# Masks of the narrow max tiles written by TensorE in an attention and FFN kernel

## Chip, cores and metric

The kernel runs on one core of one Trainium2 chip. The metric is the device time of one execution in microseconds (us); the median of the runs counts.

## What is computed

Eight batches of 1024 tokens with 256 features pass through one block: an adaptive layer norm, causal attention with 16 heads of width 16 over low-rank projections, a gated residual, a second layer norm, a two-matmul FFN without a nonlinearity between (a separate set of weights for each batch), and a gated residual. The part that matters here:

```python
scores = jnp.einsum('bqhd,bkhd->bhqk', Q, K) / math.sqrt(D_K)
causal = jnp.tril(jnp.ones((Sx, Sx), dtype=bool))
scores = jnp.where(causal, scores, -jnp.inf)
attn = jax.nn.softmax(scores, axis=-1)
out = jnp.einsum('bhqk,bkhd->bqhd', attn, V).reshape(Bx, Sx, N_HEADS * D_K)
```

The outputs and the precise form of the norm, the gates and the FFN are not touched by the change.

## The kernel before

A softmax needs the largest score of each row, and the kernel computes the scores twice. The first time ("max tiles", queries on the partitions) gives the row maxima; the second time ("score tiles", keys on the partitions) the maxima are already subtracted through three extra rows of the operand `qs`, so that ScalarE only takes the exponential.

Heads are handled in 4 groups of 4 for each batch, 32 groups in all. A group has 38 max tiles, numbered n = 0 to 37. A tile belongs to 128 queries and fills one bank of PSUM with up to 512 columns: one head with 512 or 384 keys, two heads with 256, or four heads with 128. The last tile over the keys of a query block holds the diagonal, where the upper triangle of the last 128 x 128 block has to be masked. Diagonal are: tile 0 and tile 15 (four heads x 128), tiles 1, 2, 20, 21 (two heads x 256), and eight tiles each of 384 and 512 columns.

`max_tile` (TensorE) writes the scores of a tile, line 1329. `maximum` (VectorE) takes the largest of each row. For a diagonal tile it does so head by head with one instruction that adds the mask from `mask_qk`, writes the sum back and accumulates the maximum (line 969, followed by a read of the accumulator). Otherwise one plain reduction takes all heads of the tile (line 973). The very first group (b = 0, g = 0) is different: there TensorE writes the mask into the last 128 columns of each head first (line 1327, identity times `mask_qk`, 128 columns of bf16), adds the scores on top, and VectorE always uses the plain reduction.

The work of a batch is laid out in 48 slots, 12 for each group, one for each step of (half of the queries, block of 128 keys). In a slot TensorE does, in this order: two score tiles (lines 1344 and 1346) with a max tile behind each, the weighted sum of the slot before (line 1362), a further max tile or two, a side task (projections: lines 1251, 1256 and 1260; transpositions; w2 times w1: line 1277; attention output: 1298; FFN: 1303), and the remaining max tiles. A score tile waits for ScalarE's exponential (line 864) of the slot before. The max tiles of a group run ahead of its scores by about one group; three slots before a group begins, a side task `max_t` transposes its row maxima (line 1264), VectorE makes three rows of them (lines 989 to 996), and SP's queue moves these into `qs` by DMA; the first score tile of the group (slots 0, 12, 24, 36) waits for them.

Max tiles and side tasks share a ring of three PSUM banks (`sm`): each waits until what lay in the bank three places before has been taken, by VectorE or ScalarE (`leave_ring`). Each engine does its instructions in program order.

Which max tiles go into which slot is planned at build time: `price` holds a price for each tile, `columns(slot)` the room in each slot, and the tiles of a group are spread so that the running sum of prices follows the running sum of room. In `price`, a diagonal tile of `nh` heads and width `w` costs `nh * (w + 110)`, another `nh * w + 110`.

In the batch that starts at 553.2 us of the trace, as read from TensorE's time line, slot 1 begins at 556.71 us, slot 3 at 569.67, slot 9 at 584.85, slot 10 at 587.64, slot 12 at 592.35, slot 21 at 626.28, slot 22 at 628.92, slot 26 at 642.81, slot 27 at 646.91, slot 28 at 649.58, slot 30 at 658.38, slot 33 at 668.38, slot 45 at 708.02, slot 46 at 710.57 and slot 47 at 714.16. In the plan of before the tiles of four heads x 128 and of two heads x 256 stand in slots 1, 2 (tiles 15, 20, 21), 9, 10 (0, 1, 2), 15, 16, 21, 22, 26, 28, 33, 34, 37 to 39, 45 and 46.

Of the kernel before, what the change touches and what calls it, by code (L numbers as in the profile page):

```python
# [26 lines left out]
P = 128  # L27
# [9 lines left out]
def build(nc, x, W_dq, W_uq, W_dkv, W_uk, W_uv, W_o, W1, b1, W2, b2, c, wmod, out,  # L37
# [20 lines left out]
    max_tiles = []  # L58
    for qb in range(T):
        for k0 in range(0, (qb + 1) * P, NQ):  # L60
            w = min(NQ, (qb + 1) * P - k0)
# [96 lines left out]

    price = [nh * (w + 110) if diagonal else nh * w + 110 for _, _, nh, _, w, diagonal in max_tiles]


    VECTOR_SLOTS = [(1000, (2, 3, 4, 5)), (700, (4, 6, 8, 25)), (1300, (40, 41))]
# [57 lines left out]
    with ExitStack() as ctx:  # L222
# [135 lines left out]
        def max_bank(b, g, n):  # L358
            return sm[:, n % 2 if b == 0 and g == 0 else ring_place["max", b, g, n] % RING, :]

        def leave_ring(eng, item):

            place = ring_place[item]
            if place >= RING:
                before = ring_order[place - RING]
                if before[0] == "max":
                    eng.wait_ge(s["max_taken"], (before[1] * G + before[2]) * NMAX + before[3] + 1)
                else:
                    eng.wait_ge(*taken(phase_of[before[1]], before[2]))
            else:  # L370
                eng.wait_ge(s["max_taken"], NMAX)
                eng.wait_ge(*taken(prologue, UPS[1][-1]))
# [518 lines left out]
        def _(dve):  # L891
# [64 lines left out]
            def maximum(b, g, n):  # L956
                qb, h0, nh, k0, w, diagonal = max_tiles[n]
                dve.wait_ge(s["max_scores"], b * G * NMAX + g * NMAX + n + 1)
                diagonal = diagonal and (b > 0 or g > 0)
                if diagonal:  # L960

                    nc.vector.nop(nofuse=True)
                bank = max_bank(b, g, n)
                dst = (mx[:, g % 2, h0:h0 + nh, qb] if k0 == 0 else mx2[:, g % 2, h0:h0 + nh, qb - QB])
                if diagonal:

                    for j in range(nh):
                        scores = bank[:, j * w:(j + 1) * w]
                        last = nc.vector.tensor_tensor_reduce(  # L969
                            out=scores, in0=scores, in1=mask_qk[:, NQ - w:NQ], scale=1.0, scalar=LOWEST,  # L970
                            op0=ALU.add, op1=ALU.max, accum_out=dst[:, j:j + 1])
                else:
                    last = nc.vector.tensor_reduce(dst, bank[:, 0:nh * w].rearrange("p (h k) -> p h k", h=nh), AX,  # L973
                                                   ALU.max)
                last.then_inc(s["max_taken"], 1)
                if n == NMAX - 1:

                    dve.wait_ge(s["max_taken"], (b * G + g + 1) * NMAX)
                    nc.vector.tensor_tensor(mx[:, g % 2, :, QB:T], mx[:, g % 2, :, QB:T], mx2[:, g % 2, :, :], ALU.max)\
                      .then_inc(s["m_final"], 1)  # L980
# [159 lines left out]
            def iteration(b, phase, pre, post):  # L1140
                for slot in range(NSL):

                    maxima = [m for m in maxima_of(slot) if m[0] < G or pre]
                    for m in maxima[:before_tasks(maxima)]:
                        maximum(b, *m)
                    for kind, task in slot_tasks[slot]:
                        if kind == "att" or (kind == "pre" and pre) or (kind == "post" and post):

                            task_out(phase, b, task, b if task[0] == "max_t" else b - 1)
                    for m in maxima[before_tasks(maxima):]:  # L1150
                        maximum(b, *m)
                    if pre:
                        ln1(b + 1, slot)
                    if post:
                        post_work(b - 1, phase, slot)
                    if slot in (40, 41):
                        sum_bias(b, slot - 40)
                    if not pre and slot in (30, 42, 43):
                        invert_piece((30, 42, 43).index(slot))
# [14 lines left out]
            for n in range(NMAX):  # L1174
                maximum(0, 0, n)
# [9 lines left out]
        def _(pe):  # L1185
# [121 lines left out]
            def max_tile(b, g, n):  # L1307
                qb, h0, nh, k0, w, diagonal = max_tiles[n]
                if b == 0 and g == 0:
                    if n == 0:  # L1310
                        pe.wait_ge(first_loaded[0], 192)
                    elif qb == QB and k0 == 0 and h0 == 0:
                        pe.wait_ge(first_loaded[1], 192)
                elif n == 0:

                    pe.wait_ge(stack_loaded[g % G], (b + g // G) * 192 + 192)

                if b > 0 or g > 0:
                    leave_ring(pe, ("max", b, g, n))
                elif n > 1:  # L1320
                    pe.wait_ge(s["max_taken"], n - 1)
                bank = max_bank(b, g, n)
                for j in range(nh):
                    h = g % G * GH + h0 + j
                    masked = diagonal and b == 0 and g == 0
                    if masked:
                        mm(bank[:, (j + 1) * w - P:(j + 1) * w], ident_b[:], mask_qk[:, NQ - P:NQ], start=True, stop=False,
                           skip_group_check=True)
                    last = mm(bank[:, j * w:(j + 1) * w], qs[0:ROWS, h, qb * P:(qb + 1) * P],  # L1329
                              ks[0:ROWS, h, k0:k0 + w], start=not masked, stop=True, skip_group_check=masked)  # L1330
                last.then_inc(s["max_scores"], 1)
# [34 lines left out]
            def iteration(b, phase, pre, post):  # L1366
                for slot in range(NSL):
                    g, n = divmod(slot, NST)
                    m0, m1, m2, tasks, m3 = parts_of_slot(slot, pre, post)
                    if n == 0:  # L1370

                        pe.wait_ge(s["m_loaded"], b * G * 48 + (g + 1) * 48 + 96)
                    score_tile(b, slot, 0)
                    for m in m0:
                        max_tile(b, *m)
                    score_tile(b, slot, 1)
                    for m in m1:
                        max_tile(b, *m)
                    if slot > 0:
                        weigh(b, slot - 1)  # L1380
                    for m in m2:
                        max_tile(b, *m)
                    for kind, task in tasks:
                        batch = b if task[0] == "max_t" else b + {"pre": 1, "att": 0, "post": -1}[kind]
                        task_in(phase, b, task, batch)
                    for m in m3:
                        max_tile(b, *m)
                weigh(b, NSL - 1)
# [44 lines left out]
```

## Time and profile before

| what | value |
|---|---|
| median of 3 runs | 1385.11 us (1384.63 to 1387.7) |
| profiled execution, its own time | 1387.54 us |
| its span, first to last instruction | 1385.7 us |
| mean granted TensorE clock | 0.977 |
| TensorE (PE) busy | 1310.2 us, 95% |
| VectorE (DVE) busy | 1015.8 us, 73% |
| ScalarE (ACT) busy | 821.0 us, 59% |
| GpSimd (POOL) busy | 323.3 us, 23% |

Busy times are the union of an engine's instructions. Matmuls are pipelined: a record of one goes on after its last column has entered, so that the pitch from start to start, and not the length of a record, tells what one costs in a row. PE is the matmul, PEld the weight load that overlaps it. The six batches between 226.2 and 1207.5 us are alike (162.7 to 164.3 us each) and are called steady; the first begins at 74.2 us, the last ends with the kernel.

### The profile page before, as it was taken

How to read it: one execution, taken by the hardware profiler on the slowest of the kernel's cores; microseconds unless marked ns; L12 is line 12 of the kernel's file. 1: busy time of each engine (PE TensorE's matmuls, PEld its weight loads, DVE VectorE, ACT ScalarE, POOL GpSimd, SP SyncE). 2: the span in 40 equal slices, each digit the busy share in tenths (PEclk: the TensorE clock that was granted, in tenths of full speed). 3: DMA queues.
4: the chain of work that ended last, by engine and by line, in shares of the span. 5: the costliest groups of instructions: out<-in, count | busy, mean ns of one | idle time of the engine just before them, and what ended most of it. 6: DMA issues, size and time to landing. Idle time of an engine off the chain costs nothing.

```text
span 1385.7 us, 25020 instructions
## 1 busy us (share of the span) xinstructions
PE 1310.2 (95%) x8776; PEld 640.7 (46%) x8776; DVE 1015.8 (73%) x3141; ACT 821.0 (59%) x1226; POOL 323.3 (23%) x309
## 2 busy tenths in 40 slices
PE   6889989999999999999999999999999999999996
PEld 4234435443554445444554435544455444544455
DVE  4877777877787768867778768777688777868724
ACT  4147654757556576566566675475764666645760
POOL 1300600136001450026201360013600154010203
PEclk9689999999999999999999999999999999999999
DMA  4680586309662376605754085621966137551141
GB/s 118 146 138 32 103 161 134 96 31 169 143 123 59 77 140 137 139 32 113 149 149 114 9 168 127 156 65 51 164 129 136 46 85 147 117 114 32 19 126 43
DMA packets 100492, 146.80 MB, mean 106 GB/s; under 512 B 18067, under 2 KB 55635, under 8 KB 100367
## 3 DMA queue, kind: packets, MB, share of 16 engines
q1 hardware_dynamic: 100367, 145.20, 48.7%
q8 instruction: 70, 1.15, 0.4%
q14 instruction: 55, 0.45, 0.1%
HBM read 101.26 MB, written 34.62 MB: 98 GB/s over the span
## 4 chain that ended last, share of the span: by engine, by line
PE 68%; DVE 15%; ACT 5%; DMA 5%; issue 4%; SPq 2%; POOL 1%; ACTq 0%; DVEq 0%; POOLq 0%
PE u L1362 15%; PE sm L1329 15%; PE st L1346 12%; DVE sm L969 5%; PE sm L1256 4%; PE sm L1298 4%; PE sm L1303 4%; PE sm L1277 3%; DVE mx L973 3%; PE st L1344 3%; PE sm L1251 2%; PE sm L1245 2%; ACT xn L841 2%; DVE stats L936 2%; PE sm L1260 1%
## 5 line engine op out<-in xcount | busy, mean ns | idle before, releaser
L864 ACT ACTIVATE prob<-st 128x1024 f32<-128x1024 f32 (+3 forms) x768 | 584.8, 811 | 314.9 <-PE st L1346 311.8
L969 DVE CUSTOM_DVE_ANT_0 sm<-sm,mask_qk 128x128 f32<-128x128 f32 x992 | 465.3, 513 | 154.3 <-PE sm L1329 150.5
L1329 PE MATMUL sm<-ks,qs 96*128 96x512 bf16 (+3 forms) x1536 | 451.1, 337 | 17.8 <-DVE mx L969 6.2
L1346 PE MATMUL st<-qs,ks 99*128 99x512 bf16 (+3 forms) x1536 | 409.1, 329 | 1.8 <-ACT prob L864 1.1
L973 DVE TENSOR_REDUCE mx<-sm 128x1 f32<-128x512 f32 (+2 forms) x534 | 346.4, 683 | 59.1 <-PE sm L1329 56.4
L1362 PE MATMUL u<-prob,vs 128*32 128x512 f32 (+3 forms) x3072 | 328.2, 501 | 8.7 <-ACT us L852 8.3
L1329 PEld LDWEIGHTS sm<-ks,qs 96*128 96x128 bf16 x1536 | 140.5, 98 | 276.3 <-issue 71.1
L1344 PE MATMUL st<-mask_kq,ident_b 128*128 128x128 bf16 x1024 | 205.5, 221 | 13.8 <-DMA qs<-mrow 8.4
L1346 PEld LDWEIGHTS st<-qs,ks 99*128 99x128 bf16 x1536 | 148.6, 99 | 121.3 <-ACT prob L864 20.2
L695 POOL TENSOR_TENSOR rstd<-var,half 128x8 f32<-128x8 f32 x14 | 23.0, 1642 | 577.0 <-DVE var L953 577.0
L969 DVE DVE_READ_ACCUMULATOR2_ANT mx<- 128x1 f32 x992 | 137.9, 139 | 0.1
L393 POOL TENSOR_TENSOR up_r<-up_f,parts 128x512 f32<-128x512 f32 x60 | 69.5, 1159 | 279.7 <-ACT parts L820 278.3
L1344 PEld LDWEIGHTS st<-mask_kq,ident_b 128*128 128x128 bf16 x1024 | 100.0, 99 | 59.6 <-ACT prob L864 19.9
L1362 PEld LDWEIGHTS u<-prob,vs 128*32 128x32 f32 x3072 | 61.7, 108 | 124.7 <-issue 102.5
L1137 DVE TENSOR_TENSOR w<-sm,w 128x512 f32<-128x512 f32 x56 | 38.7, 692 | 58.3 <-PE sm L1303 33.1
L819 ACT ACTIVATE up_f<-sm 128x512 f32<-128x512 f32 x57 | 34.1, 599 | 64.9 <-PE sm L1256 63.4
L396 POOL TENSOR_TENSOR parts<-up_r,parts 128x512 bf16<-128x512 f32 x60 | 69.4, 1157 | 4.7
L394 POOL TENSOR_TENSOR parts<-up_f,parts 128x512 bf16<-128x512 f32 x60 | 69.5, 1158 | 0.0
L793 ACT ACTIVATE hT<-sm,mod_b 128x512 f32<-128x512 f32 x58 | 45.2, 779 | 28.6 <-PE sm L1245 27.5
L1298 PE MATMUL sm<-wo_g,uc 128*128 128x256 f32 x232 | 57.6, 392 | 4.5 <-DVE uc L1023 4.5
L703 POOL TENSOR_TENSOR uc<-uc,w 128x1024 f32<-128x1024 f32 x14 | 32.7, 2358 | 117.6 <-DMA w<-inv_scratch 117.6
L1303 PE MATMUL sm<-w,hT 128*128 128x256 f32 x232 | 55.6, 382 | 0.0
(144 smaller groups left out, 1016.2 us busy)
## 6 DMA issues: line engine op xcount, KB each, us to landing
qs<-parts_scratch SPq DMA_DIRECT2D x186, 128.0 KB, 4.7
ks<-parts_scratch SPq DMA_DIRECT2D x186, 128.0 KB, 7.3
parts_scratch<-parts SPq DMA_DIRECT2D x30, 768.0 KB, 4.0
w<-L_ffn_W_dram SPq DMA_DIRECT2D x16, 1024.0 KB, 5.4
uc<-us SPq DMA_DIRECT2D x124, 64.0 KB, 2.4
xa<-L_attn_x_dram SPq DMA_DIRECT2D x7, 1024.0 KB, 5.7
w<-L_attn_x_dram SPq DMA_DIRECT2D x7, 1024.0 KB, 5.9
w<-inv_scratch SPq DMA_DIRECT2D x14, 512.0 KB
```

The source lines that it names most:

```text
L393: ops.tensor_tensor(up_r[:], f, p[:, 0, :], ALU.subtract).then_inc(s["split_step"], 1)
L394: ops.tensor_tensor(p[:, 1, :], f, p[:, 0, :], ALU.subtract).then_inc(s["split_step"], 1)
L396: ops.tensor_tensor(p[:, 2, :], up_r[:], p[:, 1, :], ALU.subtract)\
L864: nc.scalar.activation(prob[:, n % 2, 2 * pair:2 * pair + 2, q0:NQ], st[:, pair, :, q0:NQ], ACT.Exp, scale=SCALE).then_inc(s["exped"], 1)
L969: last = nc.vector.tensor_tensor_reduce(out=scores, in0=scores, in1=mask_qk[:, NQ - w:NQ], scale=1.0, scalar=LOWEST, op0=ALU.add, op1=ALU. ...
L973: last = nc.vector.tensor_reduce(dst, bank[:, 0:nh * w].rearrange("p (h k) -> p h k", h=nh), AX, ALU.max)
L1298: last = mm(sc_[:, j * D:(j + 1) * D], uc[:, k, (2 * i + j) * P:(2 * i + j + 1) * P], wo_g[:, k, :], start=(k == 0), stop=(k == KD - 1))
L1303: last = mm(sc_[:, j * D:(j + 1) * D], hT[:, k, (2 * i + j) * P:(2 * i + j + 1) * P], w12[:, k, :], start=(k == 0), stop=(k == KD - 1))
L1329: last = mm(bank[:, j * w:(j + 1) * w], qs[0:ROWS, h, qb * P:(qb + 1) * P], ks[0:ROWS, h, k0:k0 + w], start=not masked, stop=True, skip_gr ...
L1344: mm(st[:, pair, j, q0:q0 + P], ident_b[:], mask_kq[:], start=True, stop=False, skip_group_check=True)
L1346: last = mm(st[:, pair, j, q0:NQ], ks[:, h, kb * P:(kb + 1) * P], qs[:, h, qh * NQ + q0:(qh + 1) * NQ], start=not diagonal, stop=True, ski ...
L1362: last = mm(u[j * VC:(j + 1) * VC, q0:NQ], vs[:, kb, g * GH + j, :], prob[:, n % 2, j, q0:NQ], start=(kb == 0), stop=(kb == (qh + 1) * QB ...
```

## The change

In the diagonal tiles of up to 256 columns (tiles 0, 1, 2, 15, 20, 21) of all groups, TensorE now writes the mask under the scores, as it does for all diagonal tiles in the first group, and VectorE takes the whole tile with one plain reduction. Diagonal tiles of 384 and 512 columns stay as they are. The prices of the tiles concerned follow the rule of plain tiles: 622 instead of 952 (four heads x 128) and instead of 732 (two heads x 256). The sum of a group's prices falls from 23712 to 22612, and the planner lays some tiles into a neighbouring slot: tile 24 from slot 4 to 3, tile 3 from 11 to 10, tile 5 from 12 to 11, tile 17 from 16 to 15, tile 22's followers in slots 40 to 42, tile 2 from slot 46 to 45, and others likewise, 20 of the 48 slots in all. The first group and the tiles' arithmetic are unchanged. Of the mask matmuls that are added, 64 fall into each steady batch, 72 into the first batch with what runs ahead of it, and 40 into the last.

```diff
-    price = [nh * (w + 110) if diagonal else nh * w + 110 for _, _, nh, _, w, diagonal in max_tiles]
+    price = [nh * (w + 110) if diagonal and w > 2 * P else nh * w + 110 for _, _, nh, _, w, diagonal in max_tiles]
...
             def maximum(b, g, n):
                 qb, h0, nh, k0, w, diagonal = max_tiles[n]
                 dve.wait_ge(s["max_scores"], b * G * NMAX + g * NMAX + n + 1)
-                diagonal = diagonal and (b > 0 or g > 0)
+                diagonal = diagonal and (b > 0 or g > 0) and w > 2 * P
...
                 for j in range(nh):
                     h = g % G * GH + h0 + j
-                    masked = diagonal and b == 0 and g == 0
+                    masked = diagonal and ((b == 0 and g == 0) or w <= 2 * P)
                     if masked:
                         mm(bank[:, (j + 1) * w - P:(j + 1) * w], ident_b[:], mask_qk[:, NQ - P:NQ], start=True, stop=False,
                            skip_group_check=True)
```

## Rows read from the trace of the kernel before

**Rows 1.** The page, parts 1 and 4: busy time, and the chain that ended last.
```profile
PE 1310.2 (95%) x8776; PEld 640.7 (46%) x8776; DVE 1015.8 (73%) x3141; ACT 821.0 (59%) x1226; POOL 323.3 (23%) x309
...
PE 68%; DVE 15%; ACT 5%; DMA 5%; issue 4%; SPq 2%; POOL 1%; ACTq 0%; DVEq 0%; POOLq 0%
```

**Rows 2.** Windows (PE, PEld, DVE, ACT, POOL busy, clock): a batch, slots 1-2, 28-29.
```profile
553.20:716.00 162.80, 158.21 (x1093) 77.99 (x1090) 124.43 (x392) 102.63 (x154) 41.38 (x38) 1.00 0.53 112
...
556.71:569.67 12.96, 12.96 (x81) 8.72 (x80) 7.85 (x26) 2.73 (x5) 0.00 (x0) 1.00 0.88 130
...
649.58:658.38 8.80, 7.18 (x40) 2.51 (x40) 4.88 (x14) 8.28 (x14) 8.41 (x8) 1.00 1.05 144
```

**Rows 3.** Waits of TensorE's matmuls over the six steady batches (total us, times, longest).
```profile
PE u L1362 <- ACT us L852: 7.0, 6, 1.2
...
PE sm L1256 <- DVE mx L969: 3.9, 6, 0.7
PE sm L1329 <- DVE mx L969: 2.4, 6, 0.4
...
PE sm L1260 <- DVE mx L969: 1.3, 6, 0.4
```

**Rows 4.** Time line of TensorE in the first group: tile 0, tile 1's first mask.
```profile
40.44 0.22 PE L1327 MATMUL sm<-mask_qk,ident_b 128*128 128x128 bf16 x1
40.49 0.22 PE L1329 MATMUL sm<-ks,qs 96*128 96x128 bf16 x1
...
40.90 0.22 PE L1327 MATMUL sm<-mask_qk,ident_b 128*128 128x128 bf16 x1
```

**Rows 5.** Lines by form: busy us, mean ns of one, idle time before.
```profile
L969 DVE CUSTOM_DVE_ANT_0 sm<-sm,mask_qk 128x256 f32<-128x256 f32 x248 | 99.4, 451 | 22.5 <-PE sm L1329 22.3 <-issue 0.2
...
L969 DVE CUSTOM_DVE_ANT_0 sm<-sm,mask_qk 128x128 f32<-128x128 f32 x248 | 64.7, 321 | 9.2 <-PE sm L1329 8.3
...
L1327 PEld LDWEIGHTS sm<-mask_qk,ident_b 128*128 128x128 bf16 x32 | 3.4, 108 | 10.8 <-DVE mx L973 10.5 <-issue 0.2
```

**Rows 6.** Time line of VectorE in slots 26 to 28: start us, us, instruction.
```profile
644.69 0.30 DVE L969 CUSTOM_DVE_ANT_0 sm<-sm,mask_qk 128x128 f32<-128x128 f32 x1
...
645.75 1.28 DVE L973 TENSOR_REDUCE mx<-sm 128x1 f32<-128x512 f32 x2
...
651.28 0.46 DVE L969 CUSTOM_DVE_ANT_0 sm<-sm,mask_qk 128x256 f32<-128x256 f32 x1
...
652.04 2.25 DVE L973 TENSOR_REDUCE mx<-sm 128x1 f32<-128x512 f32 x3
```

**Rows 7.** Lines by form of VectorE in the first group, 38 to 74.2 us.
```profile
L973 DVE TENSOR_REDUCE mx<-sm 128x2 f32<-128x512 f32 x4 | 2.8, 690 | 0.2
...
L973 DVE TENSOR_REDUCE mx<-sm 128x4 f32<-128x512 f32 x2 | 1.4, 692 | 1.6 <-PE sm L1329 1.6
```

**Rows 8.** Time line of TensorE in slot 26: the side task.
```profile
645.94 1.12 PE L1256 MATMUL sm<-cqT,wuq 128*128 128x512 f32 x2 [0.74 <-DVE mx L969]
```

**Rows 9.** Time line of TensorE in slot 9: tile 0 and the weight load of the next score.
```profile
585.31 0.39 PE L1329 MATMUL sm<-ks,qs 96*128 96x128 bf16 x4
...
585.75 0.10 PEld L1344 LDWEIGHTS st<-mask_kq,ident_b 128*128 128x128 bf16 x1 [0.23 <-ACT prob L864]
```

**Rows 10.** Time line of TensorE in slots 22 and 46: last tile, side task.
```profile
630.86 0.34 PE L1329 MATMUL sm<-ks,qs 96*128 96x384 bf16 x1
631.28 1.12 PE L1256 MATMUL sm<-cqT,wuk 128*128 128x512 f32 x2
...
712.51 0.34 PE L1329 MATMUL sm<-ks,qs 96*128 96x384 bf16 x1
713.02 1.13 PE L1260 MATMUL sm<-wuv,cqT 128*128 128x256 f32 x4 [0.17 <-DVE mx L969]
```

**Rows 11.** Waits in the first batch around slot 36, 188 to 200 us.
```profile
PE st L1344 <- DMA qs<-mrow: 4.9, 1, 4.9
```

## The prediction

> **What bounds the kernel now.** I read the totals of the page first. TensorE is busy 1310.2 of 1385.7 us, VectorE 1015.8, and the chain that ended last runs over TensorE for 68% and over VectorE for 15% [rows 1]. A busy share is an average, so next come the stretches. A steady batch takes 162.80 us with TensorE busy for 158.21 [rows 2]: there are six such batches, and TensorE has 4.6 us without a matmul in each. In slots 1 and 2 it is busy in all 12.96 us while VectorE needs 7.85; in slots 28 and 29 ScalarE is busy for 8.28 of 8.80 us and TensorE for 7.18 [rows 2]. So the bound changes from slot to slot, and the reader is to see that TensorE sets most of them. Third, the waits of TensorE over the six steady batches: behind VectorE 3.9, 2.4 and 1.3 us, together 7.6, or 1.3 a batch; behind ScalarE 7.0 at one place alone [rows 3]. A matmul's record holds some time after its columns have gone in, so the real loss at such a place is larger by up to 0.2 us; the time line shows that below. VectorE, then, is late at a few places, and these I look up one by one.
>
> **What the change removes and adds.** It touches 31 of the 32 groups of four heads (the first group already works in the new way). In each, 2 tiles of four heads x 128 and 4 tiles of two heads x 256 are concerned.
>
> TensorE gains 2 x 4 + 4 x 2 = 16 mask matmuls a group, 496 in all, 64 in a steady batch. The first group shows their price in the very form: from 40.44 to 40.90 us four masks and four scores of 128 columns go by, 8 matmuls in 0.46 us, 0.0575 each, and mask and score are 0.05 apart [rows 4]. That is at the full clock; the weight load of the mask takes 108 ns by its own row [rows 5], yet the pitch shows it hidden behind the matmul ahead. I take 0.0575 us, 0.23 for a 128 tile and 0.115 for a 256 tile. The bounds are 0.05 from the closest pair and 0.108 if no load were hidden. So the raw cost is 496 x 0.0575 = 28.5 us, 3.68 a steady batch; bounds 24.8 and 53.6.
>
> The Trainium skill has a rule that weighs harder here: "TensorE: Matmul & The Clock Gate", section "Back-to-back issue gap", puts a stream of weight load and 128-column matmul pairs at about 81 ns a matmul. By that the masks would be an estimated 40.2 us instead of 28.5. The pitch of 57.5 ns in the rows differs, and the measurement decides.
>
> VectorE loses 496 masked reductions with their accumulator reads and gains 186 plain ones over 512 elements. Their own rows say 321 and 451 ns for one head [rows 5], but they overlap with the reads, so I take pitches: in slot 26 four heads of 128 go from 644.69 to 645.75, 1.06 us; two heads of 256 from 651.28 to 652.04, 0.76 us [rows 6]. The plain reduction takes 692 ns over 4 x 128 and 690 over 2 x 256 [rows 7]; back to back two take 1.28 us, so the second adds 0.59 [rows 6]. Between 0.59 and 0.69 I take 0.64: a 128 tile saves 0.42 us, a 256 tile 0.12, a group 2 x 0.42 + 4 x 0.12 = 1.32, all 31 groups 41 us (bounds 32 and 50). Most of it falls where VectorE would wait for TensorE anyway.
>
> The planner's prices fall for these tiles (952 and 732 to 622), which moves some tiles by one slot. Tile 5 leaves slot 12, where TensorE first waits for the row maxima's DMA, and comes ahead of that wait; tile 2 comes ahead of the transposition of the maxima in slot 45, which delays that transposition by about 0.3 us. No DMA and no queue entry of SP or POOL is moved past another. A moved tile is one 384- or 512-column matmul or two of 256, 0.17 to 0.23 us by the pitch per column above. I book the net of the moves at zero but for tile 5, and 0.4 us a batch either way as their bound.
>
> **Where a steady batch hides or returns some of the 3.68 us.**
> Slot 26: the matmul of line 1256 starts at 645.94 after 0.74 us behind VectorE [rows 8], whose four heads of tile 15 begin at 644.69 [rows 6]. With one plain reduction they end at 645.38, so line 1256 can start at about 645.43; TensorE itself, ready at 645.20, would come with the mask at 645.43 too. So 0.23 of masks is hidden and 0.51 comes back: 0.74. It is kept, because ScalarE's string of work through slots 28 and 29 begins with this matmul's result.
> Slot 28: the 0.23 of tiles 20 and 21 lies under that string, in which ScalarE is busy 94% [rows 2]. Without that cover it would cost 0.23 a batch.
> Slot 9: the four scores of tile 0 begin at 585.31, the weights of the next score at 585.75 after 0.23 us of waiting for ScalarE [rows 9]. With masks the tile would take 8 x 0.0575 and end at 585.77. So 0.23 is hidden; with tile 5 moved I count 0.33.
> Slots 22 and 46: the last 384-column tile ahead of the side task starts at 630.86 and 712.51, the task at 631.28 and 713.02 [rows 10]. At 0.45 ns a column (0.0575 over 128) 384 columns take 0.17, so 0.25 and 0.34 us are lost on the bank that VectorE still holds for tile 2. VectorE comes to tile 2 after tiles 0 and 1 and the row maxima. It saves there what TensorE's delayed transposition takes from it, so line 1256 finds its bank when it comes: 0.59 of masks is absorbed, and nothing comes back.
> All else is uncovered: tiles 15, 20 and 21 in slots 1, 2, 15, 16 and 37 to 39, tiles 0 to 2 in slots 33 and 34, and what slots 21, 22, 45 and 46 have over.
> A steady batch so loses 3.68 - 0.74 - 0.23 - 0.33 - 0.59 = 1.8 us, six of them 10.8.
>
> The first batch has 72 of the 496 masks, 4.1 us, with the last 40, 2.3 us. The first has one wait of 4.9 us for the row maxima at slot 36 [rows 11], which takes up at least slots 33 and 34, 0.46, and slots 9, 22 and 46 as above; it hasn't the wait of slot 26. I put it at 1.6 and the last batch at 2.0, which is a choice and worth 1.5 us either way. The sum is 10.8 + 1.6 + 2.0 = +14.4 us. The profiled execution took 1387.54 us, of which 1385.7 are the span; 1387.54 + 14.4 = 1401.9. That execution lies 2.4 us above the median of the three, so the forecast stands at 1385.11 + 14.4 = 1399.5. Its own range, from the bounds of moves, first and last batch and half of what is hidden, is +7 to +22.
>
> **The rivals.**
> *Full price.* Nothing is hidden, as TensorE is the bound and its stalls move along with it. For it speaks 95% busy; against it the waits for ScalarE in slots 9 and 28, which masks can fill. +28.5, 1413.6. If weight loads also show between the scores of a busier stretch, it goes towards 0.108 us a mask and +53.6, 1438.7; the pitch in [rows 4] speaks against that. By the pair price of the Trainium skill ("TensorE: Matmul & The Clock Gate", "Back-to-back issue gap"), all else as in my sum, it would be an estimated 1411.
> *VectorE was the real bound (faster).* The three score banks tie TensorE to VectorE within three tiles, so time saved on VectorE may come back in every stretch in which both look busy, as slot 26 shows. If a share f of the 41 us comes back and the masks cost 28.5 (1 - f), it breaks even at f = 0.41, that is 17 us or 2.3 a batch. At f = 0.6 it is -13.2, 1371.9. Against it: the waits behind VectorE are 1.3 us a batch in all [rows 3], to which the drains of some four places add less than 1, and only those fed by small tiles are touched.
> *No change.* The 64 masks fall into the 4.6 us a batch in which TensorE has no matmul, or f is near 0.4: 1385. Against it: slots 1 and 2 have no such time.
> *Group change.* Row maxima come later, and TensorE waits for their DMA at slots 12, 24, 36 and 48: tiles 0 and 1 delay the transposition by up to 0.34, 0.67 with tile 2 in slot 45. At most 0.5 us for each of 31 groups, +15 on top, 1415. The point from which it decides is where the DMA lands after the end of the slot ahead; only slot 12 is near it.
>
> **Chances.** Forecast 0.62; full price or group change 0.13; no change 0.12; faster 0.13. A difference under 0.2%, 2.8 us, is about what a measurement of this kernel can't tell from none. So faster 0.13, same 0.12, slower 0.75. The time is that of the likeliest, 1399.5. The range goes down to 1386, just within no change, and up to 1414, the full price.
>
> **What would show it.** Right: in a steady batch TensorE's matmuls rise by 64 and the batch by 1 to 2.5 us; slots 1 and 2 together grow by 0.46; line 1256 in slot 26 waits less than 0.3 us; VectorE's busy time falls while its idle time behind scores grows. Wrong: slots 1 and 2 no longer than now, masks at a pitch over 70 ns, slot 26's gain lost before slot 30, or a new wait for the row maxima at slot 12 or 48. The forecast fails most easily through the moved tiles, since each sits beside a wait that I have only in one schedule.

## The result, and the profile after

The changed kernel takes 1393.74 us (median of 8 runs, 1390.92 to 1399.34), the kernel before 1387.07 us in the same sessions (8 runs). The ratio is 1.0054, with a 95% interval of 1.0035 to 1.0074, so the change costs 7.5 us by the ratio; the medians lie 6.7 apart. The forecast was slower by 14.4 us, with +7 to +22 as its own range: the sign is right, the size is about twice what was measured. The measured 7.5 us lies at the lower edge of that range. The profiled execution took 1394.74 us, its span is 1393.0 us, 7.3 more than before.

The page after the change, busy totals and the chain that ended last (before: [rows 1]):

```profile
PE 1328.8 (95%) x9272; PEld 671.2 (48%) x9272; DVE 986.5 (71%) x2335; ACT 825.8 (59%) x1226; POOL 323.1 (23%) x309
...
PE 76%; DVE 9%; ACT 7%; issue 4%; DMA 2%; POOL 1%; SPq 1%; ACTq 0%; DVEq 0%; POOLq 0%
```

TensorE has the 496 matmuls more and is busy for 18.6 us more. VectorE is busy for 29.3 us less. Its share of the chain falls from 15 to 9%, that of DMA from 5 to 2%. The second is the first sign of something that the forecast didn't have.

Windows of the kernel before: the first batch and the six steady ones (columns: length, busy us of PE, PEld, DVE, ACT, POOL with instructions, granted clock, DMA share, GB/s).

```profile
74.20:226.20 152.00, 140.84 (x973) 59.72 (x971) 113.71 (x365) 96.11 (x141) 29.29 (x26) 0.95 0.56 106
226.20:1207.50 981.30, 953.30 (x6533) 469.29 (x6529) 745.77 (x2347) 615.79 (x924) 248.26 (x228) 0.99 0.52 111
```

The same stretches after the change, then slots 1 and 2, and slots 28 and 29 of the batch that was shown before in [rows 2].

```profile
73.80:219.80 146.00, 140.64 (x1037) 62.74 (x1036) 110.48 (x262) 97.12 (x142) 29.27 (x26) 0.98 0.56 112
219.80:1216.60 996.80, 970.84 (x6912) 493.84 (x6912) 724.15 (x1722) 619.15 (x923) 248.07 (x228) 0.99 0.51 109
555.71:569.09 13.38, 13.38 (x90) 9.23 (x89) 7.18 (x13) 2.72 (x5) 0.00 (x0) 1.00 0.90 140
649.40:659.99 10.59, 9.07 (x44) 3.39 (x44) 4.72 (x8) 8.52 (x15) 9.11 (x8) 0.84 1.07 144
```

The 7.3 us of the span are made up thus: the six steady batches +15.5 us (2.6 each), the first batch -6.0, the last, up to the start of TensorE's last matmul, -1.9 (173.7 to 171.8), and 0.4 less ahead of the first. Slots 1 and 2 grow from 12.96 to 13.38 us (by 0.47 in the mean of the six batches), which are masks in the open. Slots 28 and 29 take 10.59 us instead of 8.80, at a mean clock of 0.84 instead of 1.00. Most of this isn't the masks: before has such a batch too.

Window of the kernel before, slots 28 and 29 of the batch that starts at 388.9 us:

```profile
485.10:495.60 10.50, 8.88 (x40) 2.87 (x40) 4.88 (x14) 8.33 (x14) 9.17 (x9) 0.84 1.07 159
```

In each kernel slot 29 takes 5.5 to 5.7 us in some batches and 6.9 to 7.3 in others, and in those TensorE, which waits for ScalarE there, runs on at 1.2 GHz for a while. Its mean over the six steady batches is 6.36 us before and 6.42 after, and it goes from 5.76 to 6.92 over the kernels below, without an order that I can see. So steady batches are also compared without it: the change costs 2.5 us in each. In the batches in which slot 29 keeps the full clock it takes 5.64 us before and after.

Waits of TensorE's matmuls over the six steady batches after (before: [rows 3]; total us, times, longest):

```profile
PE sm L1329 <- ACT parts L820: 9.9, 23, 0.5
PE u L1362 <- ACT us L852: 6.9, 6, 1.2
...
PE sm L1329 <- DVE mx L969: 1.8, 6, 0.3
PE sm L1260 <- DVE mx L969: 1.1, 6, 0.2
```

The wait of line 1256 for VectorE, 3.9 us before, is gone. The wait of max tiles for ScalarE's line 820 has doubled and stands at the top. Before, it was:

```profile
PE sm L1329 <- ACT parts L820: 4.9, 12, 0.4
```

With the masks of the change and the plan of before (old prices, below) it is 4.9 us and 12 times again, so the rise belongs to the moved tiles.

Lines of VectorE's plain reductions by form in the six steady batches, then the mask matmul in the whole span:

```profile
L973 DVE TENSOR_REDUCE mx<-sm 128x2 f32<-128x512 f32 x96 | 65.4, 687 | 25.6 <-PE sm L1329 22.9
...
L973 DVE TENSOR_REDUCE mx<-sm 128x4 f32<-128x512 f32 x48 | 33.1, 690 | 8.9 <-PE sm L1329 8.8
```
```profile
L1327 PE MATMUL sm<-mask_qk,ident_b 128*128 128x128 bf16 x528 | 92.5, 225 | 2.0 <-DVE mx L973 1.6
```

### The profile page after: what moved, and what is told of

Same layout as the page of the kernel before. It is cut to its first block, busy times and chain, and to the rows that moved or that the text cites. A ratio compares the mean times of both kernels' runs of the same rounds, so it can differ in the third digit from the quotient of the medians.

```text
span 1393.0 us, 25020 instructions
## 1 busy us (share of the span) xinstructions
PE 1328.8 (95%) x9272; PEld 671.2 (48%) x9272; DVE 986.5 (71%) x2335; ACT 825.8 (59%) x1226; POOL 323.1 (23%) x309
## 4 chain that ended last, share of the span: by engine, by line
PE 76%; DVE 9%; ACT 7%; issue 4%; DMA 2%; POOL 1%; SPq 1%; ACTq 0%; DVEq 0%; POOLq 0%
PE u L1362 17%; PE sm L1329 15%; PE st L1346 13%; PE sm L1298 4%; PE sm L1277 4%; PE st L1344 4%; PE sm L1303 4%; PE sm L1256 3%; DVE mx L973 3%; ACT xn L841 2%; PE sm L1327 2%; PE sm L1245 2%; DVE sm L969 2%; PE sm L1251 2%; PE sm L1260 2%
## 5 line engine op out<-in xcount | busy, mean ns | idle before, releaser
L973 DVE TENSOR_REDUCE mx<-sm 128x1 f32<-128x512 f32 (+2 forms) x720 | 473.3, 685 | 117.3 <-PE sm L1329 112.3
L1329 PE MATMUL sm<-ks,qs 96*128 96x512 bf16 (+3 forms) x1536 | 470.7, 336 | 17.0 <-ACT parts L820 11.4
L969 DVE CUSTOM_DVE_ANT_0 sm<-sm,mask_qk 128x384 f32<-128x384 f32 x496 | 304.8, 637 | 111.4 <-PE sm L1329 107.7
L1329 PEld LDWEIGHTS sm<-ks,qs 96*128 96x128 bf16 x1536 | 149.5, 98 | 246.4 <-issue 76.3
L1327 PE MATMUL sm<-mask_qk,ident_b 128*128 128x128 bf16 x528 | 92.5, 225 | 2.0 <-DVE mx L973 1.6
L1327 PEld LDWEIGHTS sm<-mask_qk,ident_b 128*128 128x128 bf16 x528 | 51.1, 99 | 40.3 <-DVE mx L973 35.4
L969 DVE DVE_READ_ACCUMULATOR2_ANT mx<- 128x1 f32 x496 | 69.5, 140 | 0.0
L1298 PE MATMUL sm<-wo_g,uc 128*128 128x256 f32 x232 | 57.5, 392 | 4.3 <-DVE uc L1023 4.2
```

The costliest lines, as they stand in the source:

```text
L969: last = nc.vector.tensor_tensor_reduce(out=scores, in0=scores, in1=mask_qk[:, NQ - w:NQ], scale=1.0, scalar=LOWEST, op0=ALU.add, op1=ALU. ...
L1298: last = mm(sc_[:, j * D:(j + 1) * D], uc[:, k, (2 * i + j) * P:(2 * i + j + 1) * P], wo_g[:, k, :], start=(k == 0), stop=(k == KD - 1))
```

## The experiments

All are held against the kernel before, run on the same chip in the same session. Lengths of batches are read from TensorE's time line of the one profiled execution, from the first score tile of a batch to that of the next, the last batch to the start of TensorE's last matmul. "Steady" is the mean of six.

| kernel | median us | difference to before, us (95%) | first batch | steady | same, less slot 29, against before | last batch |
|---|---|---|---|---|---|---|
| before | 1387.07 | | 152.0 | 163.5 | | 173.7 |
| before, again | 1386.14 (one run) | | 151.8 | 163.7 | +0.1 | 173.0 |
| after | 1393.74 | +7.5 (+4.9 to +10.3) | 146.0 | 166.1 | +2.5 | 171.8 |
| after, again | 1395.08 (one run) | | 145.3 | 166.4 | +2.5 | 170.9 |
| old prices | 1388.14 | +2.2 (-0.4 to +5.0) | 146.0 | 164.9 | +2.0 | 171.8 |
| masks unused | 1395.19 | +9.3 (+5.8 to +12.8) | 143.8 | 165.9 | +2.7 | 172.7 |
| first batch only | 1381.66 | -5.5 (-8.6 to -2.5) | 147.8 | 164.1 | +0.1 | 170.3 |
| later batches only | 1394.19 | +9.0 (+5.7 to +12.5) | 150.2 | 165.3 | +2.1 | 171.8 |
| tile 15, slot 26 | 1383.67 | -1.5 (-4.0 to +0.8) | 147.6 | 163.4 | -0.5 | 175.1 |
| scratch order | 1383.64 (one run) | | 149.0 | 163.8 | +0.3 | 171.6 |
| first batch and slot 26 | 1377.19 | -7.2 (-10.0 to -4.6) | 145.1 | 164.2 | +0.1 | 173.3 |
| 128 tiles only | 1382.11 | -3.0 (-6.2 to 0.0) | 151.1 | 163.8 | +0.4 | 172.7 |
| scratch pad | 1389.19 (one run) | | 154.6 | 163.6 | +0.1 | 173.7 |
| first batch, masks unused | 1380.15 | -4.9 (-7.1 to -2.8) | 146.2 | 163.4 | +0.1 | 173.3 |

The differences with an interval are the measured ratio less one, times the median of before in that session (1384.62 to 1387.07 us).

**Before and after once more.** Both kernels unchanged, one run and one profile each.

> The kernel before, once more, for its profile. In the first profile of it the first batch took 152.0 us, with 4.9 us of waiting at slot 36 for the DMA of the row maxima and 3.5 us of VectorE waiting for the load of x; after the change these were 0.5 and 2.0 us and the batch 146.0 us. Theory A (luck of one execution): in this profile the first batch is below 149 us, or its two waits differ from the first profile by over 1.5 us together. Theory B (the change removed the waits): the first batch is 152 +- 1 us with the same two waits. Either way the steady batches are 162.7 to 164.3 us.

> The changed kernel, once more, for its profile. Theory A (luck of one execution): its first batch differs from 146.0 us by over 1.5 us in at least one of the runs with the changed order of tiles, here or in the runs beside it. Theory B: it is 146 +- 1 us, with no wait over 1 us at slot 36. Either way the steady batches are 165.3 to 167.0 us, 2.5 us above those of before, with 0.6 us of waiting for ScalarE's taking of line 1256's result in slot 23.

The first batch comes out at 151.8 and 145.3 us, against 152.0 and 146.0. The shorter first batch is a property of the two programs and not of one execution.

**Old prices.** The masks and the reductions of the change, with the plan of before.

```diff
-    price = [nh * (w + 110) if diagonal and w > 2 * P else nh * w + 110 for ...]
+    price = [nh * (w + 110) if diagonal else nh * w + 110 for ...]
```

> The change without its price list, so that every tile stands in the slot of before. Theory M (the moved tiles cost about 0.9 us a steady batch: 0.5 in slot 23, where tile 7 now meets the bank of line 1256's result one place early, 0.4 in slots 45 to 47, where tile 2 stands ahead of the transposition): steady batches are 1.5 us above before, about 165.0 us, slot 23 takes 3.4 us again, and the whole is +0.5 to +3 us, ratio 1.000 to 1.002, if the first batch stays short, or +9 to +12 if it doesn't. Rival (the moves are neutral, the masks cost 2.5 us a batch by themselves): steady batches stay at 166 us and the ratio at 1.005.

With the plan kept, the difference can't be told from none: +2.2 us. Without slot 29 a steady batch grows by 2.0 us. Slot 28 has 0.15 of that, and slot 29, at the full clock, takes 5.49 us instead of 5.64 and gives it back, so at one clock the old plan costs 1.8 us a batch. The forecast's sum was 1.8, or 1.9 without what it credited to the move of tile 5. The whole change costs 2.5 without slot 29, and slot 29, in which its plan has one tile more, gives nothing back at the full clock (5.64). So the moves of its plan cost 0.55 us, and 0.7 with slot 29. One is seen whole in slot 23, where TensorE's time line after the change has a wait.

```profile
631.40 1.02 PE L1256 MATMUL sm<-cqT,wuk 128*128 128x512 f32 x2
632.26 0.33 PE L1329 MATMUL sm<-ks,qs 96*128 96x384 bf16 x1
632.66 0.33 PE L1329 MATMUL sm<-ks,qs 96*128 96x384 bf16 x1
...
633.68 0.39 PE L1329 MATMUL sm<-ks,qs 96*128 96x512 bf16 x1 [0.46 <-ACT parts L820]
```

The same place with the old prices:

```profile
628.58 1.02 PE L1256 MATMUL sm<-cqT,wuk 128*128 128x512 f32 x2
629.67 0.33 PE L1329 MATMUL sm<-ks,qs 96*128 96x384 bf16 x1
630.07 0.33 PE L1329 MATMUL sm<-ks,qs 96*128 96x384 bf16 x1
...
630.90 0.39 PE L1329 MATMUL sm<-ks,qs 96*128 96x512 bf16 x1
```

After the change one more tile stands directly ahead of the weighted sum in slot 23. It needs, of the ring of three banks, the one in which line 1256 left its result, and ScalarE reads that with lines 819 and 820 until 633.6. With the old plan the fourth user of the ring comes behind the weighted sum, and the bank is free. The slot takes 4.10 us instead of 3.41.

**Masks unused.** TensorE writes the masks of the narrow tiles and the scores then overwrite them. VectorE adds its masks as before, so nothing of the computation changes.

```diff
-                    if masked:
-                        mm(..., start=True, stop=False, skip_group_check=True)
+                    if masked or (diagonal and w <= 2 * P):
+                        mm(..., start=True, stop=not masked, skip_group_check=True)
```

> The kernel before, with the same 496 mask matmuls added on TensorE, overwritten at once by the scores, and VectorE and the tiles' order as before: the price of the masks by themselves, with nothing given back. Full price (nothing is hidden): +28.5 us, ratio 1.0205, a steady batch +3.7. Partly hidden (0.23 each in slots 9, 26 and 28, and 0.6 in slots 22 and 46): a steady batch +2.4, the whole about +18, ratio 1.013. VectorE as the real bound would show as less than half the price, under +14, ratio under 1.010.

It takes 9.3 us more than before. Under 14 was the expectation's sign of VectorE as the real bound, but the stretches speak against that reading: a steady batch grows by 2.3 us, where partly hidden masks were to cost 2.4, and the first batch is 8.2 us shorter, which the expectation didn't have. Against old prices, which differs in VectorE's work alone, that is 7 us, and 1.0 in a steady batch. Without slot 29 it is 0.73: slot 26 keeps its 4.02 us instead of 3.55, slot 22 takes 3.22 instead of 3.10, and slot 46 3.40 instead of 3.27. This is what the cheaper reductions of VectorE are worth. In a steady batch they come back at those three places and nowhere else. The first batch falls to 143.8 us, though VectorE does there all that it did before.

**First batch only and later batches only.** The change with the old prices, in the first batch alone, and in the other seven alone.

```diff
-                diagonal = diagonal and (b > 0 or g > 0)
+                diagonal = diagonal and (b > 0 or g > 0) and not (b == 0 and w <= 2 * P)
...
-                    masked = diagonal and b == 0 and g == 0
+                    masked = diagonal and ((b == 0 and g == 0) or (b == 0 and w <= 2 * P))
```

Later batches only has `b > 0 and w <= 2 * P` in both places.

> The masks by TensorE only in the max tiles that run in the first batch (72 masks), the rest and all prices as before. Theory P (the masks in the first batch put its transfers in another order, so that TensorE no longer waits for the load of x at slot 5 and for the row maxima at slot 36): first batch 143 to 148 us instead of 152, steady batches 163.6 as before, the whole -4 to -8 us, ratio 0.994 to 0.997. Rival Q (the first batch depends on something else in which all kernels with masks differ from before, such as the size of the program): first batch 152 us plus up to 3, ratio 1.000 to 1.002, or short in the next kernel too.

> The masks by TensorE only in the tiles that run from the second batch on, prices as before. Theory P: the first batch keeps its waits, 152 us, the steady batches take 164.9 as with all masks and the old prices, the whole is +7 to +9 us, ratio 1.005 to 1.0065. Rival Q: the first batch is short here too, 143 to 148 us, and the ratio 1.000 to 1.002.

One is faster than before by 5.5 us, the other slower by 9.0. Their sum, +3.5, agrees with old prices (+2.2) within the intervals. So one change made two effects of opposite sign. Rival Q fails: later batches only has the longer program too, and its first batch takes 150.2 us. The steady batches of later batches only grow by 1.8 us with slot 29 and by 2.1 without it.

**Tile 15 in slot 26 alone.** The change for the one tile behind which line 1256 waited.

```diff
-                diagonal = diagonal and (b > 0 or g > 0)
+                diagonal = diagonal and (b > 0 or g > 0) and (g, n) != (3, 15)
...
-                    masked = diagonal and b == 0 and g == 0
+                    masked = diagonal and ((b == 0 and g == 0) or (g, n) == (3, 15))
```

> The masks by TensorE only for tile 15 of the group whose tile 15 stands in slot 26, where VectorE is late: 4 masks a batch, prices as before. By the working of the prediction slot 26 loses its wait and a steady batch 0.5 us; the first and last batch pay 0.23 each. So -2.5 us, ratio 0.998, if the first batch keeps its two waits (Theory P), and -8 us, ratio 0.994, if any change of the program takes them away (rival Q). Were ScalarE's work in slots 28 and 29 the bound by another chain, the gain would be gone by slot 30: ratio 1.000.

Slot 26 falls by 0.47 us in a steady batch (4.01 to 3.55), and without slot 29 the batch falls by 0.50, so nothing takes it back. Slot 29 ran at the lower clock once more often than before, and the last batch took 175.1 us; the time, -1.5 us, isn't told from none. The first batch, with 4 masks in it, takes 147.6 us, which neither theory had.

**Scratch order and scratch pad.** The instructions of before, with the four scratch tensors in device memory declared in the reverse order, and with an unused one ahead of them; the edit shown is the second.

```diff
+    nc.dram_tensor("pad_scratch", (1031, 1024), F32, kind="Internal")
```

> The kernel before, its instructions unchanged, with the four scratch tensors in the chip's memory declared in the reverse order. If the place of these tensors sets the pace of the loads that make TensorE wait in the first batch, the first batch differs from 152 us by over 2 us; if not, it is 152 +- 1 us with 4 to 5 us of waiting at slot 36.

> The kernel before, its instructions unchanged, with an unused tensor of 4 MB declared ahead of the scratch tensors, so that these lie elsewhere in the chip's memory. If their place sets the pace of the first batch's loads: the 2048-byte packets of 72 to 84 us, 225 to 237 ns in the two profiles of before, move by over 10 ns and the first batch (152 us) by over 2 us. If not, 152 +- 1 us.

With the same instructions on every engine the first batch takes 149.0, 152.0 and 154.6 us. So, by one profile each, the placement moves it by some us, with the steady batches at 163.5 to 163.8. The packets that the last expectation named, those of 72 to 84 us, take 228 ns in scratch pad, between the 225 and 237 of before, so their pace isn't what moved. Placement doesn't reach the 143.8 to 147.8 us of the kernels that have masks on TensorE in all of the first batch's narrow tiles. The kernels with none of these masks, or with those of tile 15 or of the 128 tiles alone, lie at 147.6 to 154.6. Kernels whose instructions are the same in the first batch make the comparison cleanest: old prices, first batch only, and first batch and slot 26 take 146.0, 147.8 and 145.1 us, while before, later batches only and the two of scratch take 152.0, 150.2, 149.0 and 154.6. But the gain doesn't follow the number of masks: 128 tiles only has half of them in its first batch, and that takes 151.1 us.

**128 tiles only.** The change with the old prices for the two tiles of four heads x 128, whose reduction saves most.

```diff
-                diagonal = diagonal and (b > 0 or g > 0)
+                diagonal = diagonal and (b > 0 or g > 0) and w > P
...
-                    masked = diagonal and b == 0 and g == 0
+                    masked = diagonal and ((b == 0 and g == 0) or w <= P)
```

> The masks by TensorE only in the tiles of four heads x 128, prices as before. By the prediction's terms such a tile costs TensorE 0.23 us and saves VectorE 0.42, one of two heads x 256 costs 0.115 and saves 0.12. If the gains belong to the 128 tiles, slot 26 keeps its 0.47 us, slots 1, 15, 33, 37, 45 lose 0.23 each, slots 22 and 46 absorb part: a steady batch +0.5 (164.1) against +1.3 (164.9) with both kinds, the whole 0 to -3 us, ratio 0.998 to 1.000. If the 256 tiles carry their own cost too: a steady batch 164.9 and the ratio as with both kinds, 1.0016.

It is 3.0 us below before, with no change at the edge of the interval. A steady batch grows by 0.4 us without slot 29: slots 1, 15, 33, 37 and 45 by 0.24 each and slot 21 by 0.15, against 0.46, 0.23 and 0.09 back in slots 26, 46 and 22, and 0.16 less in slot 11. The profile has nothing that would make the kernel faster by more than its first batch (151.1 for 152.0) and last batch; it is of an execution that took 1386.0 us, 3.9 above this kernel's median, so what made the others faster isn't in it.

**First batch and slot 26.** The two places that gained, together.

```diff
-                diagonal = diagonal and (b > 0 or g > 0)
+                diagonal = diagonal and (b > 0 or g > 0) and not (w <= 2 * P and (b == 0 or (g, n) == (3, 15)))
...
-                    masked = diagonal and b == 0 and g == 0
+                    masked = diagonal and ((b == 0 and g == 0) or (w <= 2 * P and (b == 0 or (g, n) == (3, 15))))
```

> The masks by TensorE in all narrow tiles of the first batch and, from the second batch on, only in tile 15 in slot 26; prices as before. If the two gains add (first batch 4 us shorter; slot 26 shorter by 0.47 us in six steady batches): -6 to -8 us, ratio 0.994 to 0.996, steady batches 163.2. If the short first batch was an accident of the program, not of its masks: first batch 149 to 152 us, ratio 0.998 to 1.000.

It is faster than both kernels, 1377.19 us, a ratio of 0.9948 (0.9928 to 0.9967) to before. Its first batch takes 145.1 us. Slot 26 gives its 0.46 us in each steady batch; slots 11 and 12 take as much on average in the profiled execution, which at 1383.58 us was the slowest of the eleven, and the steady batches take 164.2 us where 163.2 was expected. That the tile in slot 26 adds to the time's gain is not shown: the interval overlaps that of first batch only.

**First batch, masks unused.** The kernel of before, with the mask matmuls of the narrow tiles in the first batch alone, overwritten by the scores.

```diff
-                    if masked:
+                    if masked or (diagonal and b == 0 and w <= 2 * P):
```

> The kernel of before, with the narrow tiles' mask matmuls added on TensorE in the first batch alone; there the scores overwrite them (start of a new sum), and VectorE and the plan stay as before. 72 masks, 4.1 us of added TensorE work in a first batch of 152.0 us. Theory A, that more work on TensorE between the transfers is what shortens the first batch (as in the kernel with all masks unused, 143.8 us): first batch 143.5 to 147.5 us, the wait for the row maxima's DMA at slot 36 under 2 us, the long 2048-byte packets between 158 and 190 us at 198 to 225 ns on average, and the time 4 to 7 us under that of before. Theory B, that the pace of these packets differs from program to program for another reason: the packets at 230 to 256 ns and a first batch of 149 to 155 us, since masks hide in the wait or add up to 2 us; the time from -2 to +2 us against before.

Time (-4.9 us), first batch (146.2) and wait at slot 36 (1.7 us) are as theory A has them. The pace of the packets is not: those of 2048 bytes between 158 and 190 us that took over 120 ns have a mean of 234 ns, which lies in theory B's range. So 72 matmuls whose result nobody uses make the kernel faster, but not simply because the packets move faster.

**What the first batch shows.** TensorE stands still there at two places. VectorE waits for the transfer of the next batch's `xa` in slot 5, and TensorE's max tiles behind it; and the first score tile of slot 36 waits for the row maxima in `qs`. In the kernel before, from VectorE's, SP's and TensorE's time lines:

```profile
92.13 1.40 DVE L936 BATCH_NORM_STATS2 stats<-xa 128x6 f32<-128x256 f32 x4 [3.51 <-DMA xa<-L_attn_x_dram]
...
94.18 0.34 PE L1329 MATMUL sm<-ks,qs 96*128 96x384 bf16 x1 [2.75 <-DVE mx L973]
```
```profile
182.18 1.79 SPq L512 DMA_DIRECT2D qs<-mrow  x3
...
189.29 0.29 PE L1344 MATMUL st<-mask_kq,ident_b 128*128 128x128 bf16 x1 [4.88 <-DMA qs<-mrow]
```

And after the change:

```profile
90.45 0.76 DVE L936 BATCH_NORM_STATS2 stats<-xa 128x6 f32<-128x256 f32 x2 [2.02 <-DMA xa<-L_attn_x_dram]
...
91.85 0.34 PE L1329 MATMUL sm<-ks,qs 96*128 96x384 bf16 x1
```
```profile
180.77 1.79 SPq L512 DMA_DIRECT2D qs<-mrow  x3
...
183.88 0.23 PE L1344 MATMUL st<-mask_kq,ident_b 128*128 128x128 bf16 x1 [0.48 <-DMA qs<-mrow]
```

The row maxima's transfers have left SP at 183.97 us before and are awaited until 189.29, 5.3 us; after the change it is 182.56 to 183.88, 1.3 us. Ahead of them in SP's queue lie the loads of the next batch's `qs` and `ks`. The windows around the two waits, and 162 to 178 us as the time of those loads, are these before:

```profile
88.00:99.00 11.00, 8.10 (x47) 2.21 (x43) 7.23 (x21) 6.45 (x8) 0.00 (x0) 0.86 0.97 156
183.00:195.00 12.00, 7.12 (x41) 2.72 (x38) 5.43 (x18) 3.24 (x5) 0.00 (x0) 0.72 0.78 210
...
162.00:178.00 16.00, 15.75 (x92) 5.43 (x91) 11.44 (x30) 13.06 (x17) 13.47 (x12) 1.00 1.06 149
```

And after:

```profile
86.00:97.00 11.00, 10.06 (x73) 3.37 (x70) 8.95 (x24) 7.07 (x9) 0.00 (x0) 1.00 1.07 188
181.00:187.00 6.00, 5.45 (x51) 2.18 (x44) 5.30 (x16) 3.15 (x6) 0.00 (x0) 1.00 0.59 209
...
162.00:178.00 16.00, 15.31 (x99) 5.64 (x99) 11.91 (x27) 12.54 (x17) 11.40 (x10) 1.00 1.05 169
```

The DMA engines are full in both (1.06 and 1.05) and move 149 GB/s before, 169 after. With each long wait comes a second loss: after it TensorE runs at 1.2 GHz for a while (mean clock 0.86 and 0.72), and not at all where the wait is short. Slots 5 and 6 fall from 9.9 to 6.2 us, slots 35 and 36 from 11.9 to 5.4, together 10.1. The masks of the batch itself, 64 of the 72, are 3.7 us raw, of which most show elsewhere in it, and -6.0 remains.

## Why the prediction was right in sign and wrong in size

Its sum was 10.8 for the steady batches, 1.6 for the first and 2.0 for the last. The profile has +15.5, -6.0 and -1.9. Errors of opposite sign made a total within the range, and that is luck.

**Price of a mask: right.** In slot 45, after the change, TensorE's time line has tile 0 as:

```profile
710.80 0.22 PE L1327 MATMUL sm<-mask_qk,ident_b 128*128 128x128 bf16 x1
710.86 0.22 PE L1329 MATMUL sm<-ks,qs 96*128 96x128 bf16 x1
...
711.21 0.22 PE L1329 MATMUL sm<-ks,qs 96*128 96x128 bf16 x1
711.26 0.22 PE L1344 MATMUL st<-mask_kq,ident_b 128*128 128x128 bf16 x1
```

Eight matmuls in 0.46 us, 0.0575 each, as in [rows 4]. Slots 1 and 2 grow by 0.47, slots 33 and 34 by 0.48, slots 37 to 39 by 0.48: in each all of the masks (0.46) and nothing else. The rule of the Trainium skill that was weighed ("TensorE: Matmul & The Clock Gate", "Back-to-back issue gap", about 81 ns a matmul in a stream of pairs) would make it an estimated 0.65 us, and the measurement again decides for 57.5 ns. Full price (+28.5) is refuted too: of the 3.68 us a steady batch shows 2.7 with nothing given back (masks unused, without slot 29) and 2.0 with the old plan.

**Slot 26: right, 0.47 for 0.51.** After the change line 1256 has no wait left; TensorE's time line has it behind the max tile.

```profile
645.64 0.39 PE L1329 MATMUL sm<-ks,qs 96*128 96x512 bf16 x1
645.87 1.02 PE L1256 MATMUL sm<-cqT,wuq 128*128 128x512 f32 x2
```

The masks are hidden there and 0.47 us come back with tile 15 alone, kept to the batch's end, as forecast; with the changed plan, which lays other tiles about it, 0.67 come back. Slot 28 hides its 0.23 with the old plan, as forecast: it grows by 0.15, and slot 29 at the full clock falls by as much (5.64 to 5.49). With the changed plan slot 29 doesn't fall, and the 0.15 shows.

**Slots 9, 22 and 46: right with the old plan.** There slots 9 and 10 grow by 0.24 of their 0.46 us of masks, slots 21 and 22 by 0.04 and slots 45 and 46 by nothing. Of these last 0.92 us, 0.88 are absorbed, where I had 0.59: the bank that lines 1256 and 1260 waited for comes free sooner, as forecast, and slot 46 gives back 0.36.

**VectorE's saving: too large.** I took 41 us, with 32 as the lower bound. VectorE is busy for 29.3 us less. The reductions take 687 and 690 ns by the rows above, since they seldom stand back to back: by pitch a 256 tile saves 0.07 and a 128 tile 0.37, 31 groups 32 us. Little hung on it, since most of it falls into waits. That VectorE was the real bound is refuted: masks unused against old prices puts the worth of all of it at 7 us (some 3 to 11 with both intervals), a sixth of 41 and less than the break-even of 17.

**The moved tiles: booked at zero, bound 0.4, measured 0.55 a steady batch, 0.7 with slot 29 at the full clock.** Slots 23 and 24, which have no mask, grow by 0.48 with the new wait. Slots 45 and 46 grow by 0.70 where the old plan has nothing: tile 2 now stands ahead of the transposition of the row maxima, as forecast, and line 1260 still waits for its bank.

```profile
716.10 1.13 PE L1260 MATMUL sm<-wuv,cqT 128*128 128x256 f32 x4 [0.19 <-DVE mx L969]
```

The moves give 0.20 back in slot 26, and what other slots gain and lose by a tile cancels nearly. That the forecast "fails most easily through the moved tiles" was right for the steady batches. The step that failed there is "I book the net of the moves at zero". Through it a steady batch grew by 2.6 us, over the 1 to 2.5 that were to show the forecast right.

**First and last batch: the step that failed most.** "The first has one wait of 4.9 us for the row maxima at slot 36 [rows 11], which takes up at least slots 33 and 34" took that wait as a cover of fixed end, under which masks cost nothing. What happens is more: the wait itself shrinks to 0.5 us, as its transfer lands 5 us earlier in the batch (115.1 us after the batch's start before, 110.1 after), and with the wait goes the stretch at 1.2 GHz behind it. I had read the wait and not the clock next to it. The same holds for slot 5. So the term of 1.6 measured -6.0. The term of 2.0 for the last batch measured -1.9. There slot 12 ran at the lower clock before and not after (5.83 to 4.12 us), and its wait for row maxima fell from 2.0 to 1.0 us; but before again has 4.28 us in that slot with nothing changed. The last batch takes 170.3 to 173.7 us over kernels whose instructions are the same there (first batch only, before), so I put no cause to those 1.9 us.

**What stays open.** That the masks of all narrow tiles, as added TensorE work in the first batch, make the kernel faster by some 5 us is shown (first batch, masks unused, -7.1 to -2.8); the added work by itself is not shown to be the cause, as with half of it the first batch still takes 151.1 us (128 tiles only). Why the transfers land earlier is not. The pace of the loads doesn't order the kernels: first batch only has 140 GB/s in the window of 162 to 178 us and a first batch of 147.8, scratch pad 143 and 154.6. Scratch placement moves it by up to 3 us either way with the instructions kept.

```profile
162.00:178.00 16.00, 15.75 (x101) 5.89 (x100) 12.12 (x27) 12.97 (x18) 12.23 (x11) 1.00 1.07 140
```

(First batch only, the window of the loads.) Nor is it settled what decides in which batches slot 29 runs at the lower clock: old prices has a mean of 5.76 us there, before 6.36, after 6.42. Of the 0.66 us between old prices and after, 0.15 is there at the full clock too; the rest, 3 us over six batches of the difference between the two spans, hangs on it.

## What to carry to other kernels

Work that is laid on the bound engine shows in full wherever no wait stands beside it, and the few places where it doesn't can be found one by one on the time line; a new plan that comes with it has to be priced as a change of its own, by asking for each moved tile whose bank it takes. A stage with a long wait for a transfer is not to be booked as free cover: the landing can move, and with the wait goes what the clock lost behind it. Where a change gains in one stage and loses in another, make it in the first alone: first batch and slot 26 is 7.2 us faster than before, the whole change 7.5 slower.

## What the runs showed of the hardware

With the same instructions, and other places of the scratch tensors in device memory, the first batch took 149.0 to 154.6 us, by one profile each. DMA engines that are full (share 1.05 to 1.07) moved between 140 and 169 GB/s in the same stage of different kernels. After TensorE stood still for 4.88 us, the mean clock of the 12 us around it was 0.72; after 0.48 us it stayed at 1.00.
